# Three edits around one attention block: perturbation tiers computed earlier, convolution banks scaled as they leave PSUM, kept rows added by TensorE

## What was changed

- A new function `dve_tiers`, called in the routed block of layer 0, computes from the thresholds a tile of tiers for three of the four weight sets (two of 512 columns, one of 4). In layer 1 `perturb` for those sets, seven operations each, becomes `spread` with two. The set `b2` keeps the seven (eight with a row mask).
- VectorE takes all eight convolution banks out of PSUM and multiplies each by the film scale on the way. ScalarE no longer copies bank 7, and the separate multiplies of `tail_sum` are gone on VectorE and on GpSimd.
- TensorE adds `U` to the shift part of bank 7 by one more matmul with the identity for every tile; GpSimd's `film_and_u` is gone.

```diff
@@ -1211,6 +1211,7 @@
         self.dve_choose(e, 1)
         self.dve_weigh(e, 1)
         self.k.ssm.dve_sum(e)
+        self.k.thresholds.dve_tiers(e)
         for g in range(GROUPS // 2):
             self.dve_bias(e, g)
         self.prologue["dve"][0](e)
@@ -1465,11 +1466,10 @@
     a_full, a_laid, c_full, cT_laid, f_full, f_laid = (sem(n) for n in ("attnT_full", "attnT_laid", "cT_full", "cT_laid", "film_full", "film_laid"))
     xs_step, xs_done = sem("xs_step"), sem("xs_done")
 
-    b_full, b_laid, b_last = sem("conv_full", 8), sem("conv_laid", 7), sem("conv_last_laid", 1)
+    b_full, b_laid = sem("conv_full", 8), sem("conv_laid", 8)
     k.conv_done = b_full
-    y_step, y_done = sem("y_step", GROUPS - 2), sem("y_done", GROUPS - 2)
-    y0_step, y0_done = sem("y0_step", 2), sem("y0_done", 2)
-    fo_done, yb_done, xb_done = (sem(n, GROUPS) for n in ("film_and_u", "y_biased", "x_biased"))
+    y_done, y0_done = sem("y_done", GROUPS - 2), sem("y0_done", 2)
+    yb_done, xb_done = (sem(n, GROUPS) for n in ("y_biased", "x_biased"))
     hid_full, hid_laid = sem("hid_full", HID * GROUPS), sem("hid_laid", HID * GROUPS)
     ht_full, ht_laid, o_full, o_added = (sem(n, GROUPS) for n in ("hinT_full", "hinT_laid", "ffn_full", "ffn_added"))
     k.sums_read = o_added
@@ -1589,13 +1589,10 @@
         if isinstance(t, int) and t < route.PAIRS:
             route.pool_pair(e, t)
 
-    def tail_sum(e, engine, g, step, done, n):
+    def tail_sum(engine, g, done):
 
         yg = XS[:, bass.ts(g, GT), :]
         fo = FO[:, bass.ts(g, GT), :]
-        engine.tensor_tensor(yg, yg, fo[:, :, 0:D], ALU.mult).then_inc(step.sem, 1)
-        e.wait_ge(step.sem, step.at(n + 1))
-        e.wait_ge(fo_done.sem, fo_done.at(g + 1))
         engine.tensor_tensor(yg, yg, fo[:, :, D:2 * D], ALU.add).then_inc(done.sem, 1)
 
     def pool(e):
@@ -1621,10 +1618,6 @@
 
         G = nc.gpsimd
 
-        def film_and_u(g):
-            shift = FO[:, 4 * g:4 * g + 4, D:2 * D]
-            G.tensor_tensor(shift, shift, U[:, 4 * g:4 * g + 4, :], ALU.add).then_inc(fo_done.sem, 1)
-
         def bias_x(g):
             xg = k.x[:, 4 * g:4 * g + 4, :]
             G.tensor_tensor(xg, xg, rows[:, 3, :].unsqueeze(1).to_broadcast([P, GT, D]), ALU.add).then_inc(xb_done.sem, 1)
@@ -1635,18 +1628,14 @@
             G.tensor_tensor(yg, yg, rows[:, 4, :].unsqueeze(1).to_broadcast([P, GT, D]), ALU.add).then_inc(yb_done.sem, 1)
 
         def pool_sum(g):
-            tail_sum(e, G, g, y_step, y_done, g - 2)
+            tail_sum(G, g, y_done)
 
         e.wait_ge(f_laid.sem, f_laid.at(TILES))
-        e.wait_ge(u_kept.sem, u_kept.at(TILES))
-        for g in range(GROUPS):
-            film_and_u(g)
         e.wait_ge(prep.sem, prep.at(7))
         e.wait_ge(ln_out_done.sem, ln_out_done.at(TILES))
         for g in range(4):
             bias_x(g)
-        e.wait_ge(b_laid.sem, b_laid.at(7))
-        e.wait_ge(b_last.sem, b_last.at(1))
+        e.wait_ge(b_laid.sem, b_laid.at(8))
         lnC.pool_rstd(e, 0)
         lnC.pool_rstd(e, 1)
         pool_sum(2)
@@ -1784,18 +1773,18 @@
         late_tiles(e, lambda t, s: dve_step(e, t, s))
         k.perturb(e)
 
-        for q in range(7):
+        e.wait_ge(f_laid.sem, f_laid.at(TILES))
+        for q in range(8):
             e.wait_ge(b_full.sem, b_full.at(q // 2 * 2 + 2))
-            V.tensor_copy(XS[:, :, 16 * q:16 * q + 16], ps[:, q, :].rearrange("p (d t) -> p t d", t=TILES)).then_inc(b_laid.sem, 1)
-
-        e.wait_ge(b_laid.sem, b_laid.at(7))
-        e.wait_ge(b_last.sem, b_last.at(1))
-        e.wait_ge(f_laid.sem, f_laid.at(TILES))
-        tail_sum(e, V, 0, y0_step, y0_done, 0)
+            d16 = slice(16 * q, 16 * q + 16)
+            V.tensor_tensor(XS[:, :, d16], ps[:, q, :].rearrange("p (d t) -> p t d", t=TILES), FO[:, :, d16], ALU.mult).then_inc(b_laid.sem, 1)
+
+        e.wait_ge(b_laid.sem, b_laid.at(8))
+        tail_sum(V, 0, y0_done)
         e.wait_ge(y0_done.sem, y0_done.at(1))
         lnC.dve_stats(0)
         lnC.dve_aggregate(e, 0, False)
-        tail_sum(e, V, 1, y0_step, y0_done, 1)
+        tail_sum(V, 1, y0_done)
         lnC.dve_apply(e, 0, 0)
         e.wait_ge(y0_done.sem, y0_done.at(2))
         lnC.dve_stats(1)
@@ -1940,11 +1929,7 @@
         pipelined_tiles(e, lambda t, s: act_step(e, t, s), tail=4)
         act_last_film(e, TILES - 1, 1)
         nc.scalar.activation(k.preload[:], k.half[:, 0:1], ACT.Gelu)
-        e.wait_ge(b_full.sem, b_full.at(8))
-        nc.scalar.copy(XS[:, :, 112:128], ps[:, 7, :].rearrange("p (d t) -> p t d", t=TILES)).then_inc(b_last.sem, 1)
-
-        e.wait_ge(b_laid.sem, b_laid.at(7))
-        e.wait_ge(b_last.sem, b_last.at(1))
+        e.wait_ge(b_laid.sem, b_laid.at(8))
 
         def turn_copy(n):
             e.wait_ge(ht_full.sem, ht_full.at(n + 1))
@@ -2007,7 +1992,9 @@
 
     def pe_film(e, t, s):
         e.wait_ge(cT_laid.sem, cT_laid.at(t + 1))
-        T.matmul(ps[:, 7, :], cT[:, s, :], wf, start=False, stop=True).then_inc(f_full.sem, 1)
+        T.matmul(ps[:, 7, :], cT[:, s, :], wf, start=False, stop=False)
+        e.wait_ge(u_kept.sem, u_kept.at(t + 1))
+        T.matmul(ps[:, 7, 3 * D:4 * D], k.ident[:], U[:, t, :], start=False, stop=True).then_inc(f_full.sem, 1)
 
     def pe_step(e, t, s):
 
@@ -2140,6 +2126,7 @@
         self.k, self.io = k, io
         sem = lambda n: k.sem("thr_" + n)
         self.w_in, self.ready, self.counted, self.total, self.read, self.step = (sem(n) for n in ("loaded", "ready", "counted", "totals", "totals_read", "step"))
+        self.tiers = sem("tiers")
         self.abs = k.sb("thr_abs", [P, 1024 + 8])
         self.hits = k.sb("thr_hits", [P, 2, 1024 + 8], BF16)
         self.need = k.sb("thr_need", [P, 8])
@@ -2215,6 +2202,17 @@
     @property
     def value(self):
         return self.cur[:].bitcast(F32)
+
+    def dve_tiers(self, e):
+
+        V = self.k.nc.vector
+        e.wait_ge(self.step.sem, self.step.at(3 * self.BITS - 1))
+        for i, (at, n, _) in enumerate(self.sets[0:3]):
+            V.tensor_scalar(self.hits[:, 0, at:at + n], self.abs[:, at:at + n], self.value[:, 2 * i:2 * i + 1], 2.0, ALU.is_ge, ALU.mult).then_inc(self.tiers.sem, 1)
+        for i, (at, n, _) in enumerate(self.sets[0:3]):
+            e.wait_ge(self.tiers.sem, self.tiers.at(i + 1))
+            V.scalar_tensor_tensor(self.hits[:, 1, at:at + n], self.abs[:, at:at + n], self.value[:, 2 * i + 1:2 * i + 2], self.hits[:, 0, at:at + n],
+                                   ALU.is_le, ALU.subtract).then_inc(self.tiers.sem, 1)
 
 
 def ffn1(k, io, freed):
@@ -2302,14 +2300,21 @@
                 go(V.tensor_scalar(xq, xq, only, None, ALU.mult))
             go(V.tensor_tensor(dst, w, xq, ALU.add))
 
+        def spread(dst, w, at):
+
+            width = w.shape[-1]
+            go(V.scalar_tensor_tensor(mq[:, 0:width], th.hits[:, 1, at:at + width], -1.0, w, ALU.max, ALU.mult))
+            go(V.scalar_tensor_tensor(dst, mq[:, 0:width], 0.8, w, ALU.mult, ALU.add))
+
         rows8 = slice(0, GT * E)
+        e.wait_ge(th.tiers.sem, th.tiers.at(6))
         V.tensor_scalar(bw, wr, bet, None, ALU.mult)
         V.tensor_reduce(own[rows8, :], k.ident[rows8, 0:GT * E].rearrange("p (j x) -> p j x", x=E), AX.X, ALU.add)
         V.tensor_reduce(odd[rows8, :], k.ident[rows8, 1:GT * E:E], AX.X, ALU.add)
-        perturb(w1[:, 1, :], w1[:, 0, :], th.abs[:, 0:512], 0)
+        spread(w1[:, 1, :], w1[:, 0, :], 0)
         flat2 = w2.rearrange("p x c d -> p x (c d)")
-        perturb(flat2[:, 1, :], flat2[:, 0, :], th.abs[:, 512:1024], 1)
-        perturb(b1[:, 1, :], b1[:, 0, :], th.abs[:, 1024:1028], 2)
+        spread(flat2[:, 1, :], flat2[:, 0, :], 512)
+        spread(b1[:, 1, :], b1[:, 0, :], 1024)
         go(V.tensor_scalar(wr, wr, gam, None, ALU.mult))
         go(V.tensor_scalar(a2[rows8, 0:D].bitcast(I32), b2[rows8, :].bitcast(I32), 0x7FFFFFFF, None, ALU.bitwise_and))
         perturb(b2[rows8, :], b2[rows8, :], a2[rows8, 0:D], 3, rows8, odd[rows8, :])
```

## What the kernel has to compute

```python
# layer 1, attention block (per tile: top 32 of 64 scores, context c_t, FiLM, then S4D)
u = layernorm(x_text, g_norm_in, b_norm_in)
scale_in, shift_in = jnp.split(c_t @ W_film_in + b_film_in, 2, axis=-1)
x = u * (1.0 + mod_gate * scale_in) + mod_gate * shift_in
y = s4d(x, ...)                        # a causal convolution of 64 steps per channel
scale_out, shift_out = jnp.split(c_t @ W_film_out + b_film_out, 2, axis=-1)
y = y * (1.0 + mod_gate * scale_out) + mod_gate * shift_out
xt = x_text + y
h = layernorm(xt, g_ffn, b_ffn)
h = gelu(h @ W1 + b1) @ W2 + b2
return layernorm(xt + h, g_norm_out, b_norm_out)

# layer 1, feed-forward block: its weights W1, W2, b1, b2 are perturbed by magnitude
tier = jnp.where(a >= thr_top, -1.0, jnp.where(a <= thr_bot, 1.0, 0.0))   # a = abs(w)
perturbed = w + 0.8 * w * tier
```

## Where the time went without the edit

| quantity | before |
|---|---|
| median of 3 runs | 1464.55 us (1461.54 to 1468.75) |
| span of the profiled execution | 1472.1 us |
| PE (TensorE matmul) busy | 1315.6 us, 89% |
| DVE (VectorE) busy | 1092.2 us, 74% |
| ACT (ScalarE) busy | 906.6 us, 62% |
| POOL (GpSimd) busy | 708.8 us, 48% |

### One profiled run, no edit

The page is one execution under the profiler, slowest core; times in us unless marked ns, Lnnn a source line. Parts: engine busy times, 40 slices in busy tenths (PEclk is TensorE's granted clock), DMA queues, the critical chain, the costliest instruction groups (busy, mean ns, idle before and its releaser), DMA issues.

```text
span 1472.1 us, 49263 instructions
## 1 busy us (share of the span) xinstructions
PE 1315.6 (89%) x17517; PEld 1012.5 (69%) x17517; DVE 1092.2 (74%) x4511; ACT 906.6 (62%) x1997; POOL 708.8 (48%) x1359
## 2 busy tenths in 40 slices
PE   6999999999757777788878799989999999999997
PEld 5788888888646444444546667667777777788885
DVE  6878878887432999999989743348889998866664
ACT  5666666565424776777413355455788888855553
POOL 3655555576444888776457421114434333333330
PEclk9999999999867998999989899999999999999999
DMA  8050000000444000800030010000000000000000
GB/s 193 3 129 0 0 0 1 3 28 14 123 136 119 15 15 17 187 1 1 2 69 1 1 38 0 0 1 2 3 2 0 0 3 3 2 10 7 7 15 23
DMA packets 67152, 43.15 MB, mean 29 GB/s; under 512 B 24746, under 2 KB 63492, under 8 KB 66884
## 3 DMA queue, kind: packets, MB, share of 16 engines
q1 hardware_dynamic: 58628, 33.97, 9.4%
q0 software_dynamic: 2048, 4.20, 1.0%
q10 hardware_dynamic: 6336, 3.15, 0.7%
HBM read 28.71 MB, written 12.58 MB: 28 GB/s over the span
## 4 chain that ended last, share of the span: by engine, by line
PE 60%; DVE 20%; ACT 8%; issue 7%; POOL 2%; DMA 1%; another core or an unknown queue 1%; DVEq 0%; SPq 0%; ACTq 0%; POOLq 0%
DVE arena L1711 5%; PE ps L2698 4%; PE ps L2350 4%; PE ps L337 4%; PE ps L344 4%; DVE arena L1705 4%; PE ps L386 4%; PE ps L2341 4%; PE ps L2705 4%; PE ps L366 4%; PE ps L2779 3%; PE ps L377 3%; PE ps L357 2%; PE ps L2759 2%; PE ps L2692 2%
## 5 line engine op out<-in xcount | busy, mean ns | idle before, releaser
L3211 POOL TENSOR_TENSOR arena<-arena 128x512 f32<-128x512 f32 x64 | 67.9, 1060 | 109.3 <-DVE arena L3133 109.3
L1711 DVE MATCH_REPLACE8 arena<-arena 128x64 f32<-128x64 f32 x512 | 101.7, 208 | 0.5 <-issue 0.2
L2203 DVE TENSOR_SCALAR_CACHE_REDUCE thr_hits<-thr_abs,thr_candidate 128x512 bf16<-128x512 f32 (+1 forms) x248 | 101.7, 476 | 0.0
L2350 PEld LDWEIGHTS ps<-arena,toeplitz 128*128 128x128 f32 x512 | 63.4, 192 | 21.8 <-issue 12.2
L1705 DVE MAX8 arena<-arena 128x8 f32<-128x64 f32 x512 | 75.8, 210 | 2.9 <-issue 2.0
L2423 ACT ACTIVATE toeplitz<-ps,arena 128x512 f32<-128x512 f32 x64 | 42.3, 685 | 57.8 <-PE ps L2341 57.7
L616 POOL TENSOR_TENSOR arena<-arena 128x1024 f32<-128x1024 f32 x32 | 61.4, 1919 | 33.8 <-DVE arena L557 33.8
L538 DVE TENSOR_REDUCE arena<-ps 128x16 f32<-128x1024 f32 x32 | 39.1, 1223 | 51.3 <-PE ps L357 51.3
L2698 PE MATMUL ps<-arena,toeplitz 96*128 96x128 f32 x512 | 70.5, 281 | 7.4 <-ACT arena L2932 5.1
L3185 POOL TENSOR_TENSOR ln_veps<-ln_mv,eps 128x1 f32<-128x1 f32 x64 | 12.3, 192 | 128.6 <-DVE ln_mv L2971 128.5
L386 PEld LDWEIGHTS ps<-arena 128*64 128x64 f32 x1024 | 60.3, 139 | 19.7 <-issue 11.3
(11 more groups left out here) (472 smaller groups left out, 4223.6 us busy)
## 6 DMA issues: line engine op xcount, KB each, us to landing
toeplitz<-ssm_toeplitz_scratch SPq DMA_DIRECT2D x2, 2048.0 KB, 18.1
arena<-L_ffn_packed SPq DMA_DIRECT2D x24, 128.5 KB, 3.1
toeplitz<-L_ffn_packed SPq DMA_DIRECT2D x24, 128.5 KB, 2.1
f_rows<-arena SPq DMA_DIRECT2D x2, 1536.0 KB, 9.5
f_outs<-arena ACTq DMA_DIRECT2D x12, 256.0 KB, 2.3
ssm_toeplitz_scratch<-ssm_padded_kernel SPq DMA_DIRECT2D x1, 2048.0 KB, 11.3
out<-x_res SPq DMA_DIRECT2D x8, 256.0 KB, 2.3
arena<-ctx SPq DMA_DIRECT2D x2, 768.0 KB, 5.9
```

The lines of the kernel that those rows point to most:

```text
L1711: ins = V.match_replace(W2[:, s, h, :], m8[:, r, h, :], src[:, s, h, :], TAKEN)
L2203: ins = V.tensor_scalar(self.hits[:, j, at:at + n], self.abs[:, at:at + n], self.cand[:, c:c + 1].bitcast(F32), 0.0, ALU.is_ge, ALU.add, a ...
L2350: last = nc.tensor.matmul(ps[:, 3 + x % 2, j * P:(j + 1) * P], hT[:, u % 3, j * P:(j + 1) * P], w2[:, x, c, :], start=(c == 0 and j == 0), ...
L3211: G_.tensor_tensor(probs, probs, rc[:, s, :].unsqueeze(2).to_broadcast([P, heads, CTX]), ALU.mult).then_inc(s_prob.sem, 1)
```

## A guess before measuring

VectorE was taken to set the pace where the change acts, with TensorE's convolution binding afterwards; 8.1 us there plus 2 to 3 in the feed-forward, some 10.5 us saved, gave 1454 us, range 1448 to 1460.

## Measured

New time over old: 0.993, so faster.

The kernel takes 1455.57 us (median of 6 runs, 1450.25 to 1457.95) instead of 1464.94 (6 runs beside it, 1461.54 to 1469.68). The ratio is 0.993, with a 95% interval of 0.9906 to 0.9955: 9.4 us less. The profiled executions differ by more, 1448.5 us of span against 1472.1, and half of that, 11.6 us, lies ahead of the changed block: in the profile of before everything up to the first top-k operation takes 477.3 us, and in the seven other profiles of this study 464.0 to 469.3, three of which leave that part as it was. A profile shows one execution, and not the median one: the profiled one of the changed kernel took 1450.25 us, the fastest of its six. So stretches are compared here, and not places in the span.

The account below looks back on a forecast made before the run.

Parts of the forecast that it names:

- VectorE ready before the convolution ends: Ahead of the feed-forward: VectorE free near 728 us, TensorE's convolution then binds, ending near 743; 8.1 us saved.
- The feed-forward: In the feed-forward: GpSimd loses six multiplies, VectorE loses less time, but TensorE is nearly full; 2 to 3 us saved.
- TensorE's clock as the cause of that: Follow-ups' rival for the feed-forward: without idling ahead of it TensorE gets full clock, near 64 us; no chance given.
- The tiers in the routed block: In the routed block: the tiers add about 3 us to VectorE, where it idles; counted as nothing.
- The extra matmul in every tile: Top-k pipeline: film copy delay hidden by ScalarE's wait, counted nothing; rival 0.45 us per tile, 14.4 us, 1471 us; slower 0.04.
- The sum: Whole kernel: the savings ahead of and in the feed-forward together come to some 10.5 us.

Follow-up runs that it names:

- the kept rows on TensorE alone: Kernel before, with only GpSimd's eight adds of film and kept rows (U) replaced by TensorE's extra matmul per tile; 1458.83 us, ratio 0.996.
- the second measurement: The whole change timed once more, unaltered, on one chip with the film scale alone; 1455.62 us, ratio 0.9931 against the kernel before.

## Looking back

### Why the prediction was right, and where its sum was not

The prediction was 1454 us, and 1455.57 were measured. Its account of the head of the block was right, its size for the feed-forward was less than half of what was measured, and it took for granted that what a stretch saves arrives in the time.

**The main cause of the outcome is VectorE, in two places.** Ahead of the feed-forward VectorE's work shrank from 27.6 us to 8.2, which shortened the path by 7.9 us; in the feed-forward it was the engine that set the pace, and its shorter operations saved 6.6. Both rest on the same thing, work of GpSimd that held VectorE up, and in the first place a shorter program did as well.

- *VectorE ready before the convolution ends* (the prediction: free about 8 us after the top-k pipeline, then TensorE's convolution binds, 8.1 us saved). Right. VectorE was free 8.2 us after the pipeline (27.6 before), the convolution ended 23.3 us after it (forecast 23.1), and the stretch to the first statistics fell from 33.35 to 25.42 us, 7.9 saved. The prediction gave the credit to both edits together, and took it that GpSimd's eight adds ran beside most of the 27.6 us. They ran for 11.67 us of them, and the bias additions behind them, 4.95 us, held VectorE up as well. The runs showed that either edit is enough: with the tiers alone the stretch was 26.5 us, with the kept rows on TensorE alone 25.6. Each brings VectorE in ahead of the convolution's end, by cutting 21 operations to six or by taking away most of the work beside them (the perturbation then took 19.5 us), and no more is to be had there.
- *The feed-forward* (the prediction: 2 to 3 us, because TensorE is nearly full). This is the term that was mis-sized: the stretch fell from 70.56 to 63.91 us, 6.6. With the film scale alone it was 64.6 and 64.5 us; with the tiers alone, the kept rows alone, or both, 70.6. TensorE's fullness was the wrong witness. In the kernel before VectorE worked 48.1 of 50 us there and TensorE 43.0, so VectorE's stretched operations were the path. With six multiplies off GpSimd, VectorE's normalising took 12.5 us instead of 17.3 and its final scale-and-add 15.0 instead of 16.2; its own two multiplies went as well, one of them (0.66 us) inside this stretch. That adds up to the 6.6 us.
- *TensorE's clock as the cause of that* is out: with the kept rows alone its granted clock over the stretch was 0.98 (0.90 in the kernel before) and the stretch still took 70.6 us; with the film scale alone it was 0.97 and the stretch took 64.6.
- *The tiers in the routed block* (counted as nothing). Nothing was seen: up to the first top-k operation the four profiles with them take 464.0 to 466.5 us, three of the four without them 464.2 to 469.3 and the kernel before 477.3.
- *The extra matmul in every tile* (counted as nothing, with 14.4 us as the way to a slower kernel). The pipeline took 243.1 to 244.1 us with it and 242.6 to 244.2 without. At the end the convolution starts 8.2 us after the pipeline instead of 7.5, where 0.4 had been put down for the matmul; with the tiers alone, which have no such matmul, it starts 9.1 us after, so the 0.7 is no clean price of it. In both of these profiles one pair of the pipeline's last matmuls took twice as long (2.08 and 2.07 us, 1.13 in the kernel before). In the second profile of the whole change that pair took 1.12 us and the convolution starts 7.8 us after, 0.3 later than before the change.
- *The sum* (10.5 us). The two stretches saved 14.6 us in the profile and the time fell by 9.4, in the second measurement by 10.6. The prediction came out near the time because a term that was too small stood beside a loss that it did not have, and that is luck. Where that loss lies is not settled. The part behind the feed-forward took 647.6 to 653.3 us in the eight profiles, with no order by edit, so 4 to 5 us cannot be told from scatter there. Every profile has stretches in which TensorE was granted half its clock (the means over the eight are 0.958 to 0.971). The long ones in or behind the changed block were in the kernel without the film scale, through a convolution that then took 24.8 us instead of 15.1, and in a later block, 12 us long in one profile of the whole change and 14 us in one of the film scale alone. The whole change took 1455.62 us beside 1458.40 for the film scale alone, 2.8 us apart, where the stretches promise 8; the median granted clock of the two was 0.964 and 0.963, so a lower clock of the whole change is not what the executions show.

The Trainium skill, on its page "SBUF — State Buffer", section "Who interferes with whom", says that VectorE and GpSimd share one pair of ports, that this pair is an exclusive lock, and that a VectorE instruction with two inputs in SBUF contends with a GpSimd instruction that reads SBUF. The traces agree: with the film scale alone a four-column operation with two such inputs took 1.19 us while GpSimd's bias additions ran, about as long as one of them (4.94 us for four), and with the kept rows alone one took 0.17 us right after they had ended. The additions that VectorE makes out of PSUM in the feed-forward, with one input in SBUF, were not stretched: 678 ns each before and 679 with the whole change.

### What to carry to other kernels

Ask of each stretch which engine is full in it before pricing an edit; an engine that is busy for 43 of 50 us may still be waiting for one that is busy for 48. Where GpSimd works beside VectorE on the path, count GpSimd's instructions, since each can hold up an operation of VectorE's for about its own length, even one of four columns (1.19 us instead of 0.17 here); look at the trace for which operations are held up, since not all are. And two edits that both end in front of the same floor, here the end of the convolution, are worth one of them: measure each alone before adding up.

### What was not expected of the hardware

TensorE's granted clock fell to 0.50, the lower of its two levels, in the middle of a convolution on which it was busy 10.00 of 10.00 us, and stayed there to its end; in the changed kernel the same 512 matmuls ran at a granted clock of 1.00 and took 15.1 us. Times of one and the same kernel scatter by up to 16 us (1447.89 to 1463.89 for the whole change), more than any of these edits is worth, so that only the stretches of the traces told the edits apart. The scatter goes with the clock: in each of the seven series of executions of a changed kernel the slower ones tended to have the lower mean granted clock (correlations of time and clock from -0.59 to -0.96), in the last of the whole change from 0.970 at 1447.89 us to 0.958 at 1463.89. That the clock makes the scatter is not shown by this, as no run held it fixed.
